# Top-64 attention: the general path for rows that lack keys, rolled up into a loop

### What is the reference?

```python
pre = jnp.einsum('bhqd,bhkd->bhqk', q, k) * scale + bias[None]
pre = jnp.where(causal, -jnp.inf, pre)
_, topk_idx = jax.lax.top_k(pre, 64)
sparse_mask = jnp.zeros((B, H, T, T), dtype=bool).at[bi, hi, ti, topk_idx].set(True)
att = jnp.where(causal[None, None] | ~sparse_mask, -jnp.inf, pre)
y = jnp.einsum('bhqk,bhkd->bhqd', jax.nn.softmax(att, axis=-1), v)
```

### What was edited?

Only the body of `take_all` is changed. Before, each of the eight blocks `r` has its own eight rounds, each operation waited for before the next, written out once in the code of each of the 64 pairs. After, the scores are copied to `below` first, and a loop of eight rounds in VectorE's own program has the max of all eight blocks and then the replace of all eight; the last two operations work on all blocks at once.

```diff
--- before.py
+++ after.py
@@ -1909,15 +1909,19 @@
                 once = Chain(dve, repair)
                 once.restart()
                 once(v.memset(spare[:], 0.0))
-                for r in range(J):
-                    rest, got = tile(below, r), best[:, r, :]
-                    for turn in range(TOPK // 8):
-                        of = rest if turn else tile(score[i % BUFFERS], r)
-                        once(v.max(got, of))
-                        once(v.match_replace(rest, got, of, NEG))
-
-                    once(v.tensor_scalar(rest, rest, -1e29, NEG, ALU.is_gt, ALU.mult))
-                    once(v.tensor_tensor(tile(score[i % BUFFERS], r), tile(score[i % BUFFERS], r), rest, ALU.add))
+                of = score[i % BUFFERS]
+                once(v.tensor_copy(below[:], of[:]))
+                with dve.Fori(0, TOPK // 8):
+                    once.restart()
+                    for r in range(J):
+                        v.max(best[:, r, :], tile(below, r)).then_inc(repair, 1)
+                    dve.wait_ge(repair, J)
+                    for r in range(J):
+                        v.match_replace(tile(below, r), best[:, r, :], tile(below, r), NEG).then_inc(repair, 1)
+                    dve.wait_ge(repair, 2 * J)
+                once.restart()
+                once(v.tensor_scalar(below[:], below[:], -1e29, NEG, ALU.is_gt, ALU.mult))
+                once(v.tensor_tensor(of[:], of[:], below[:], ALU.add))
                 once(v.memset(kth[:], -3e29))
 
             def check(i):
```

### What does the profiler show before the change?

One profiled execution on the slowest core, in us unless ns is written; L12 is line 12 of the kernel. 1 busy time (PEld: TensorE's weight loads), 2 busy tenths in 40 slices (PEclk: granted clock), 3 DMA queues, 4 the chain that ended last, 5 costly groups with the idle time before them and its releaser, 6 DMA issues. The chain is left out here.

```text
span 4584.5 us, 55069 instructions
## 1 busy us (share of the span) xinstructions
PE 2907.0 (63%) x14937; PEld 1539.2 (34%) x14937; DVE 3168.9 (69%) x7494; ACT 2256.0 (49%) x5549; POOL 1554.2 (34%) x3715
## 2 busy tenths in 40 slices
PE   3544466666644442666666666667766746999986
PEld 1333222322223330343333333334333422444433
DVE  4667697888977676777777777777775456666624
ACT  1111344342511104777777777777775211555553
POOL 0000173554620003666666666666664000000000
PEclk8767787888877765666666666666667765999987
DMA  1000000000000001000000000000000031222200
GB/s 46 0 0 0 14 0 0 0 0 0 0 0 0 12 22 29 15 15 15 16 17 15 15 15 16 16 16 15 16 15 8 19 68 32 32 33 33 32 1 21
DMA packets 60404, 71.31 MB, mean 16 GB/s; under 512 B 29396, under 2 KB 32788, under 8 KB 59796
## 3 DMA queue, kind: packets, MB, share of 16 engines
q1 hardware_dynamic: 60024, 67.32, 7.0%
HBM read 52.05 MB, written 14.68 MB: 15 GB/s over the span
## 5 line engine op out<-in xcount | busy, mean ns | idle before, releaser
L1985 ACT ACTIVATE unused<-score,point 128x256 uint8<-128x256 f32 (+7 forms) x1152 | 680.7, 593 | 20.2 <-POOL point L1710 19.8
L1996 ACT ACTIVATE pT<-banks 128x512 f32<-128x512 f32 (+3 forms) x768 | 364.4, 476 | 367.8 <-PE banks L1791 367.2
L770 POOL TENSOR_TENSOR gain<-du,b_now 128x1024 f32<-128x1024 f32 x128 | 413.0, 3246 | 215.8 <-DVE state L823 133.7
L922 PE MATMUL banks<-seen,ident 128*128 128x512 f32 x512 | 310.0, 738 | 209.2 <-DVE seen L829 209.2
L1854 DVE TENSOR_SCALAR_CACHE_REDUCE score<-banks 128x256 f32<-128x256 f32 (+3 forms) x992 | 424.9, 450 | 17.3 <-PE banks L1761 15.0
L1722 POOL TENSOR_TENSOR below<-score,pen 128x256 f32<-128x256 f32 (+7 forms) x512 | 420.3, 844 | 37.3 <-DVE pen L1884 25.3
L129 POOL TENSOR_TENSOR rstd<-vare,minus_half 128x8 f32<-128x8 f32 x33 | 54.0, 1637 | 1115.3 <-DVE vare L121 1115.3
L823 DVE TENSOR_TENSOR_SCAN state<-decay,gain 128x1024 f32<-128x1024 f32 x128 | 406.9, 3217 | 24.6 <-POOL gain L770 12.0
L1495 ACT ACTIVATE pT<-banks 128x256 f32<-128x256 f32 (+7 forms) x512 | 324.8, 650 | 195.1 <-PE banks L1404 118.8
L1474 DVE TENSOR_REDUCE best<-banks 128x1 f32<-128x512 f32 (+3 forms) x512 | 289.1, 587 | 177.0 <-PE banks L1376 94.8
L1788 PE MATMUL banks<-qh,kh 86*128 86x512 bf16 (+3 forms) x768 | 325.6, 425 | 128.0 <-ACT rows L2005 93.3
(11 more groups left out here) (326 smaller groups left out, 6491.5 us busy)
## 6 DMA issues: line engine op xcount, KB each, us to landing
qh<-q_parts SPq DMA_DIRECT2D x576, 16.0 KB
kh<-k_parts SPq DMA_DIRECT2D x576, 16.0 KB
qh<-q_parts SPq DMA_DIRECT2D x144, 64.0 KB
kh<-k_parts SPq DMA_DIRECT2D x144, 64.0 KB
q_parts<-qs SPq DMA_DIRECT2D x8, 768.0 KB, 3.8
k_parts<-ks SPq DMA_DIRECT2D x4, 768.0 KB, 7.5
pair_sums<-sums_now SPq DMA_DIRECT2D x64, 36.0 KB, 1.5
sums<-pair_sums SPq DMA_DIRECT2D x1, 2304.0 KB, 9.7
```

What stands on the lines that cost most here:

```text
L770: nc.gpsimd.tensor_tensor(gain[:, c, :], du[:, c, :], b_now[:, slot, :], ALU.mult).then_inc(gain_ready, 1)
L922: last = mm(yp[:, (2 * c + h) * BANK:(2 * c + h + 1) * BANK], k.ident[:], seen[:, c, h * BANK:(h + 1) * BANK], start=False, stop=True, ski ...
L1985: last = nc.scalar.activation(unused[:, at], score[i % BUFFERS][:, at], ACT.Sign, bias=bias[:, r:r + 1], accum_out=signs[:, i % CLASSES, r ...
L1996: nc.scalar.activation(pT[:, pT_at[u]:pT_at[u] + q1 - q0], slot(t)[:, 0:q1 - q0], ACT.Exp, scale=1.0 / SHRINK).then_inc(tile_read, 1)
```

### How fast was the old version?

| | before |
|---|---|
| median of 3 runs | 4591.41 us (4587.74 to 4591.92) |
| profiled execution: its time, its span | 4586.31 us, 4584.5 us |
| TensorE busy | 2907.0 us, 63% |
| VectorE busy | 3168.9 us, 69% |
| ScalarE busy | 2256.0 us, 49% |
| GpSimd busy | 1554.2 us, 34% |
| mean granted clock of TensorE | 0.744 |

### What did the forecast say?

The top-64 stage was taken as a pipeline of 64 slots of some 27 us, with VectorE standing 176.4 us at the jump. 35 fewer long standstills at 1.4 us take 49 us from 4591: 4542 us, range 4515 to 4574 us.

### Did it help?

Faster: a run takes 1.4% less time than it did.

| | before | after |
|---|---|---|
| median of 4 executions | 4591.66 us (4587.74 to 4596.65) | 4528.77 us (4519.58 to 4533.64) |
| profiled execution, its span | 4584.5 us | 4525.9 us |
| ratio to before, 95% interval | | 0.986 [0.9848, 0.9873] |
| VectorE idle before the memset behind the check | 176.4 us | 49.9 + 11.2 = 61.1 us |
| first check to last check (63 slots, profiled execution) | 3528.5 - 1823.6 = 1704.9 us | 3467.8 - 1819.6 = 1648.2 us |

The changed kernel is 62.9 us faster by the medians. The two profiled executions differ by 58.6 us, and 1704.9 - 1648.2 = 56.7 us of that lie between the first and the last check. What the few microseconds beyond that are is not shown; the four executions of the kernel after lie up to 14 us apart.

A forecast was written before the change was run, and what follows sets the result against it.

The forecast's parts named there:

- Only jumped-over code changes: In the top-64 stage, none of the general path's 146 operations ran; the change neither removes nor adds executed work.
- The two levels of the standstill, 3.5 and 1.27 us: VectorE before the memset behind the check: 3.48 and 1.27 us, the 2.2 us between them read as an instruction fetch.
- How many long standstills go: At VectorE's jump over the general path, long standstills fall from 43 to about 8 of 64: 35 x 2.2 = 77 us.
- The body before is most of one block, of 16 KB: General path's 146 operations at about 72 bytes are over 10 KB, most of a 16 KB block; the loop 2 to 3 KB.
- How much of it reaches the end: Per slot, 1.4 of the 2.2 us saved was estimated to return; ScalarE's and GpSimd's waits absorb part in some slots.
- The sum: Whole kernel: 35 x 1.4 = 49 us saved, from 4591 us to 4542 us.
- The other side: At VectorE's jumps, loop branches or shifted code make the remaining 21 long, 46 us more, 4637 us; slower given 0.04.

### Why was the prediction right in the time, and where its terms were off?

The main cause of the measured gain of 62.9 us (4591.66 to 4528.77 us; ratio 0.986, 95% interval 0.9848 to 0.9873) is the length of the jump over a body that never runs: before, it often left behind more than the next block of instructions, and VectorE then stood idle until the block of its target had been fetched. Once in each of the 64 pairs VectorE tests a count and jumps over the general path. Before, the jump passed 213 instructions of the compiled program, and in 42 pairs VectorE then stood 3.5 us before its next memset. After, it passes 37 and never stands longer than 1.3 us. From the test in the first pair to the test in the last the profiled executions take 1704.9 and 1648.2 us, so 57 us of the gain lie there. With memsets that never run appended to the rolled-up body until the jump passed 212 instructions, the kernel took 4593.2 us again; with 292 it took 4613.3 us, slower than before.

- *Only jumped-over code changes.* The prediction said that none of the 146 operations ran, so that no work is saved. Right: 7494 instructions of VectorE are in the profile of both kernels, and its busy time differs by 2.7 us.
- *The two levels of the standstill, 3.5 and 1.27 us, are fetches of instructions that miss or hit.* Right, and the runs sharpened it. Instructions come in blocks of 8.2 KB, 128 of them. A jump that passes two borders of a block pays the 3.5 us, one border 1.27 us, none 0.91 us. That they are fetches shows in the packets of instructions: one starts 2.1 to 1.6 us before the memset in 150 of the 151 long standstills of all kernels that were run, and in 9 of the 130 at 1.27 us. The page "Runtime: NRT & Kernel Launch" of the Trainium skill, section "Instruction fetch mechanics", says that a taken branch whose target lies outside the current window of two pages stalls for a fetch; by that rule a jump over one border is cheap and one over two is not, and the traces agree. That page gives blocks of 16 KiB or 256 instructions; here TensorE's packets are 16.4 KB, but those of the queue that brings VectorE's program are 8.2 KB, and a border every 128 instructions accounts for 373 of 384 standstills where one every 256 accounts for 201. The measurement decides.
- *How many long standstills go: from 43 to about 8, 77 us of standing.* The 43 were right (42), the 8 were not: none is left. The idle time before the memset falls by 176.4 - 61.1 = 115.3 us, about 95 us of it from the long standstills that became short and about 20 us from the step to 0.91 us, which 55 checks took and which the prediction did not have. Its numbers fit a rule that it does not state, the chance of a long standstill being the length of the body over the length of a block. In fact a jump shorter than a block passes one border at most, and a long standstill takes two. A jump of 213 instructions over blocks of 128 passes two borders from 213 - 128 = 85 of 128 places, which makes 85 / 128 x 64 = 42 pairs.
- *The body before is most of one block, of 16 KB.* Wrong, and it is where luck came in. The packets of 16 KB are those of the other queue, which brings TensorE's program; the queue that brings VectorE's has 2.24 MB / 273 = 8.2 KB. The 72 bytes for an instruction divide bytes brought by instructions in the profile, which leave out waits, branches and all that is jumped over; a block of 8.2 KB with 128 instructions makes 64. The body before is one block and two thirds, also because match_replace is two instructions. With the right block the prediction's own rule would have left about 37 / 128 x 64 = 18 long standstills and saved 25 x 1.4 = 35 us, an estimate. The block twice too large and the wrong rule for a short jump offset each other.
- *How much of it reaches the end: 1.4 of 2.2 us for each long standstill.* About right. With 80 memsets that never run in the rolled-up body, so that the jump passes 116 instructions, the 42 long standstills are gone and 59 of 64 stand at 1.27 us; from the first test to the last that gives 1704.9 - 1648.4 = 56.5 us, or 1.35 us for each. The further step to 0.91 us gives nothing back: 1648.4 against 1648.2 us, with 15.8 us less idle time. In all, 56.7 of the 115.3 us come through between the first test and the last. GpSimd waited 139 us less for VectorE's reciprocal behind the check, but 103 us more for ScalarE's sign counts, and VectorE 53 us more for GpSimd. That the next engine of the loop took over is read from these waits; no run tests it.
- *The sum.* 35 x 1.4 = 49 us was forecast; 42 x 1.35 = 57 us came between the first test and the last, and 62.9 us in the medians. The time of 4528.8 us lies in the stated range of 4515 to 4574 us. The step with the larger error is the count, 35 for 42; about 6 us of the medians' difference lie outside that stretch and are not explained.
- *The other side, short jumps made long by shifted code, 4637 us.* It did not come: a jump of 37 instructions cannot pass two borders that are 128 apart. The mechanism itself is real, and the jump over 292 instructions shows it: all 64 standstills long and 21.6 us more than before.

What rivals were ruled out: not the form of the body (with the loop kept and the length put back the time was 4593.2 us), and not the amount of code that the queue must bring (with the same padding cut into three pieces elsewhere in the slot the queue brought 275 packets, as before, and the kernel took 4536.2 us). What stays open: of what the last 0.91 us consist. A register load and the test lie in it, and no kernel was run without them.

### What carries over to other kernels?

Code that never runs can have a price where it is jumped over: keep a body behind a rare condition no longer than one block of instructions (here 128 on VectorE), and count compiled instructions, not source operations. Here a loop did it; a body cut into shorter ones may do the same, as the padding in three pieces suggests. In a trace, look for idle time just behind a branch, above all with the releaser "issue", that has discrete levels for the same work. When one engine of a loop over engines gets faster, expect only part of it at the end: here 1.35 us for a standstill shorter by some 2.3 us, and nothing for one shorter by 0.3 us. Look at whom the next engine then waits for.

### What was not expected of the hardware?

- The price is a step at two borders: with the jump just under one block (116 instructions) 4533.7 us, with 212 instructions 4593.2 us.
- One border alone costs 0.36 us of standstill (0.91 us without a border in the jump, 1.27 us with one), and none of it showed in the time: 1648.4 us from the first test of the count to the last with 59 standstills at 1.27 us, 1648.2 us with 9.
- VectorE's program comes in blocks of half the size of TensorE's: packets of 8.2 KB against 16.4 KB.
- A block that lies wholly inside a jump can be left out by the queue: 252 packets with the jump over 292 instructions, 273 with the jump over 212, though the program is 40 blocks longer.
